# The maxima's parts copied once and spread over eight heads' rows by a DMA

### What is the reference?

```python
# L0, inside _L0_cond_ref
attn = softmax(einsum("bhid,bhjd->bhij", q, k) / sqrt(HD), axis=-1)
...
# L3, inside _attention
attn = jnp.einsum('blhd,bmhd->bhlm', q, k) / scale
p = jax.nn.softmax(attn, axis=-1)
```

### What does the change do?

ScalarE copies the 24x256 block once into a new tile `mrows` (one region for each half), waits for its own copy, and issues a DMA from its own queue that reads each row eight times and writes it into the eight heads' places of Qst. The turned scores wait for this DMA (`m_in`) in place of the copy (`m_cut`). TensorE's waits that free the PSUM bank stay on `m_cut`. Before a later copy, ScalarE waits for the earlier DMA out of the same region.

```diff
@@ class Heads
+        self.m_in = [s(f"m_in{hf}") for hf in range(2)]
@@ build
+        mrows = sb("mrows", [P, 2, S], BF16)
@@ turned
                 if h % 8 == 0:
-                    pe.wait_ge(a.m_cut, r.n * 2 + h // 8 + 1)
+                    pe.wait_ge(a.m_in[h // 8], r.n * 16 + 16)
@@ maxima_cut
                 act.wait_ge(a.mt_made, r.n * 2 + hf + 1)
-                go(Qst[r.par][QROWS:SROWS, 8 * hf:8 * hf + 8, :],
-                   ps[QROWS:SROWS, b, 0:S].unsqueeze(1).to_broadcast([MROWS, 8, S]), ACT.Copy).then_inc(a.m_cut, 1)
+                if r.past(1):
+                    act.wait_ge(a.m_in[hf], r.n * 16)
+                go(mrows[QROWS:SROWS, hf, :], ps[QROWS:SROWS, b, 0:S], ACT.Copy).then_inc(a.m_cut, 1)
+                act.wait_ge(a.m_cut, r.n * 2 + hf + 1)
+                act.dma_start(Qst[r.par][QROWS:SROWS, 8 * hf:8 * hf + 8, :],
+                              mrows[QROWS:SROWS, hf, :].unsqueeze(1).to_broadcast([MROWS, 8, S])).then_inc(a.m_in[hf], 16)
```

### What did one profiled run look like?

How to read it: one execution, slowest core, us unless ns; L and a number is a source line. 1 busy time by engine, 2 the same in 40 slices (tenths; PEclk the granted TensorE clock), 3 DMA queues, 4 the chain that set the end, 5 groups by cost and what they waited for, 6 DMA issues and landing times.

```text
span 1788.8 us, 31034 instructions
## 1 busy us (share of the span) xinstructions
PE 1629.7 (91%) x9842; PEld 1262.4 (71%) x9843; DVE 844.0 (47%) x1935; ACT 798.5 (45%) x1577; POOL 506.8 (28%) x829
## 2 busy tenths in 40 slices
PE   5789999999749999999999986899989999999998
PEld 4556666666428888888888864677767777777766
DVE  5578878888640000000000334556555555665543
ACT  3456666676512222222222325555545555555431
POOL 1235555555530000000000314444324333332000
PEclk7899999999969999999999998999999999999999
DMA  6565555565442122121222253333323333332100
GB/s 164 166 165 145 134 134 145 129 149 145 168 147 67 54 85 85 35 85 41 85 91 78 76 133 94 75 89 81 87 71 85 80 89 80 87 92 64 34 10 14
DMA packets 132651, 171.55 MB, mean 96 GB/s; under 512 B 15360, under 2 KB 108576, under 8 KB 131760
## 3 DMA queue, kind: packets, MB, share of 16 engines
q1 hardware_dynamic: 109728, 118.92, 26.1%
q0 software_dynamic: 12736, 41.43, 6.9%
q10 hardware_dynamic: 10064, 9.70, 1.6%
HBM read 108.37 MB, written 57.43 MB: 93 GB/s over the span
## 4 chain that ended last, share of the span: by engine, by line
PE 69%; DVE 6%; issue 6%; DMA 6%; ACT 3%; POOL 2%; SPq 2%; ACTq 0%; DVEq 0%; POOLq 0%
PE ps L1110 14%; PE ps L1162 12%; PE ps L1123 7%; PE ps L1242 6%; PE ps L1096 6%; PE ps L799 5%; PE ps L921 4%; PE ps L897 3%; PE ps L907 3%; PE ps L936 2%; PE ps L1222 2%; DMA xt<-in_xT 1%; PE ps L956 1%; DMA oT<-oT 1%; SPq L472 1%
## 5 line engine op out<-in xcount | busy, mean ns | idle before, releaser
L1646 DVE TENSOR_REDUCE mx<-ps 128x2 f32<-128x512 f32 x512 | 350.3, 690 | 153.6 <-PE ps L897 127.0
L1325 ACT ACTIVATE pr<-ps 128x512 f32<-128x512 f32 x512 | 298.2, 598 | 138.1 <-PE ps L907 120.6
L1162 PE MATMUL ps<-xnT,ew 128*128 128x256 f32 x1024 | 249.2, 388 | 23.2 <-issue 14.2
L1110 PE MATMUL ps<-hid,ew 128*128 128x256 f32 x1152 | 255.5, 380 | 2.0 <-ACT hid L1415 1.9
L1841 DVE TENSOR_TENSOR ey<-ps,eb 128x512 f32<-128x512 f32 x36 | 24.9, 692 | 472.6 <-PE ps L1123 472.6
L897 PE MATMUL ps<-Kst,Qst 96*128 96x256 bf16 x1024 | 203.3, 282 | 39.9 <-DMA Qst<-qk_parts 23.7
L1110 PEld LDWEIGHTS ps<-hid,ew 128*128 128x128 f32 x1152 | 216.0, 190 | 31.9 <-ACT hid L1415 3.9
L1162 PEld LDWEIGHTS ps<-xnT,ew 128*128 128x128 f32 x1024 | 186.8, 192 | 62.2 <-issue 25.0
L907 PE MATMUL ps<-Qst,Kst 120*128 120x256 bf16 x1024 | 199.4, 277 | 16.5 <-ACT pr L1325 14.9
L897 PEld LDWEIGHTS ps<-Kst,Qst 96*128 96x128 bf16 x1024 | 88.9, 100 | 126.6 <-DVE mx L1646 38.2
L1415 ACT ACTIVATE hid<-ps,c 128x256 f32<-128x256 f32 x144 | 59.5, 472 | 204.7 <-PE ps L1096 198.6
(11 more groups left out here) (262 smaller groups left out, 2203.6 us busy)
## 6 DMA issues: line engine op xcount, KB each, us to landing
qk_parts<-parts SPq DMA_DIRECT2D x64, 384.0 KB, 2.9
Kst<-qk_parts SPq DMA_DIRECT2D x64, 192.0 KB
Qst<-qk_parts SPq DMA_DIRECT2D x64, 192.0 KB
ex<-expert_in SPq DMA_DIRECT2D x37, 256.0 KB, 2.7
expert_out<-ey ACTq DMA_DIRECT2D x36, 256.0 KB, 2.1
Kst<-qk_parts SPq DMA_DIRECT2D x64, 128.0 KB
Qst<-qk_parts SPq DMA_DIRECT2D x64, 128.0 KB
ew<-in_W POOLq DMA_DIRECT2D x16, 512.0 KB, 6.1
```

The costliest lines, as they stand in the source:

```text
L1110: last = mm(bank(2 + m, 0), w2[:, k, m * P:m * P + P], hid[:, 0, k, :], start=k == 0, stop=k == MB - 1)
L1162: last = mm(bank(b, u), Wgu[:, k, lo:lo + P], n2T[:, k, :], start=k == 0, stop=k == KB - 1)
L1325: go(pr[:, h % 8, :, :].rearrange("p a s -> p (a s)"), bank(T_BANK + h % 2), ACT.Exp, scale=SCALE).then_inc(a.exp_done, 1)
L1646: v.reduce_max(mx[:, :, h], two(S_BANK + h % 2), axis=AX).then_inc(a.s_max, 1)
```

### How fast was the old version?

| what | value |
|---|---|
| time, median of 3 | 1790.55 us |
| profiled execution | 1790.33 us, its span 1788.8 us |
| TensorE busy | 1629.7 us (91%) |
| VectorE, ScalarE, GpSimd busy | 844.0, 798.5, 506.8 us |
| the copy into Qst (L1330) | x64, 119.7 us in all, 1870 ns each |
| TensorE matmuls idle until that copy ended | 6.5 us (L961, 13 times), 5.7 us (L1052, 15 times), 0.2 us (L944) |
| TensorE weight loads idle until it ended | 12.7 us (L961), 9.8 us (L1052) |
| matmuls of the turned scores (L907) idle until an exponential ended, whole kernel | 14.9 us |

### Did it help?

Slower: a run takes 1.5% more time than it did.

The changed kernel takes 1817.83 us (median of 4 runs, 1811.01 to 1819.15) against 1790.24 us of the kernel before (median of 4). The ratio is 1.0149, with a 95% interval of 1.0132 to 1.0166: 27 us slower, where 14 us faster was forecast. The profiled execution took 1811.01 us, its span is 1809.5 us.

What follows compares the result with a forecast made beforehand. TensorE was taken to bound the kernel where the change acts. From 1790.6 us, minus 15 (first attention), minus 1.5 (second), plus 2 (possible delay of oT's transfer), it predicted 1776 us, range 1763 to 1789.

Steps and rivals of the forecast that it cites:

- What bounds it, and where: TensorE bounds both attentions; about 15 us gained in some 14 rounds of the first, 1 to 2 us in the second.
- The copy's own cost: ScalarE's 24x256 copy costs about 0.42 us, taken from a pair of 128x256 activations in 0.84 us; the old copy took 1.87.
- The issue: ScalarE waits for its own copy and issues a DMA, 0.38 us; with copy and register work about 0.95 us.
- The gain of 15 us: First attention: 1.1 of TensorE's 1.9 us idle per round back in some 14 rounds, from earlier bank release and exponentials.
- The landing: The DMA lands 2.1 us and more after issue; turned scores need it 5 us or more later, so it should be hidden.
- the strongest way to the other side: DMA's 512-byte pieces queue behind stack loads; turned scores wait 1 us a round beyond the saving, 1800 us; slower given 0.09.

### Why was the prediction wrong?

**What bounds it, and where (right).** The prediction put the effect in the first attention, whose TensorE idles 22.5 of 300 us, and little in the second. That is where it came, though as a loss: in the profiled execution the first attention lost 21.3 us and the start of the second 2.4 us; the second's steady rounds gained 2.7 us, against 1 to 2 forecast for it.

**The copy's own cost (right).** The prediction put the copy of 24x256 at 0.42 us, and it took 0.38 us. TensorE's stalls behind the old copy (9.1 us between 150 and 450 us) went as forecast.

**The issue (mis-sized).** What the issue of the new DMA costs ScalarE was put at 0.38 us, from another DMA that ScalarE issues; this one, 24 rows read eight times each, takes 0.79 us. With the copy ScalarE is held 1.19 us, where 0.95 us was forecast, against 1.87 us before, so it gets 0.6 to 0.7 us back and not 0.9.

**The gain of 15 us (wrong).** The prediction added up the stalls that the copy ended and part of the waits for the exponentials, and took them as gained. With the copy shortened and no DMA at all, the kernel took 1787.7 us against 1790.1 us, a ratio of 0.9988 (0.9973 to 1.0004), so the gain is about 2 us and not told from none. In its profiled execution TensorE waited between 150 and 450 us for the DMAs that move rows within the attention's output tile oT 7.2 us in place of 0.9, and for VectorE's row maxima 5.8 in place of 2.5. That it came sooner to these products and a stall ahead of one was slack of the next is how these rows are read here; no run held one of the two waits back.

**The landing (the step that failed, and the main cause).** The prediction said that the DMA lands 2.1 us and more after its issue, is needed 5 us or more later, and so is hidden. Both figures failed. Undisturbed it does move its last piece 2.3 us after the issue; but for the first half of the heads it moved it 4.6 to 5.5 us after, in the first attention's steady rounds (ten, issued between 177 and 432 us). And TensorE came for it 3.7 to 4.5 us after the issue, not 5 us or more, and was released 5.1 to 6.4 us after. It waited for it 20.1 us between 150 and 450 us, and 30.5 us over the kernel. This wait is the larger part of the 27 us: with the same DMA sent to a spare tile and no wait for it the ratio to the kernel before fell from 1.0149 to 1.0041, by 19 us. With the DMA for the second half of the heads alone, so without the first half's wait, issue and traffic, it fell to 1.0017. What was left of the loss with nobody waiting is 7 us above the kernel before, and 9 us above the kernel with the short copy and no DMA: the DMA's issue and traffic together, which no run told apart.

**Why it lands late.** The prediction did name pieces that queue behind the stacks' loads (the DMAs that fill Qst and Kst), but as the strongest way to the other side, with 1 us a round beyond what is saved and 1800 us; it was that, at 1.8 us a round between 150 and 450 us and with nothing saved beside it. The stacks' loads for the next sequence are issued just ahead, 4 KB a row, and they aren't spread evenly: in a DMA of the second attention, followed piece by piece, two DMA engines still worked on them when the others were done, and the last 32 of its 192 pieces stood there. In the first attention the one issued at 204.34 us had ten of twelve engines done 3.9 us after its issue and the last two 5.5 and 6.0 us after. With four of the six loads into that half of the stacks left out, the last piece moved 2.3 to 2.8 us after the issue and the wait was gone between 150 and 450 us. That run took 1786.6 us, but it also moves less data, so its time doesn't price the wait. GpSimd's scatters of rows to the experts, which also were in flight, weren't the reason: issued earlier, they left the last piece at 4.5 to 5.8 us, and in the second attention, which has none, the DMA of the second half, issued behind that half's loads, is as late (4.3 to 5.7 us); nobody waits for it in those rounds, as it is needed seven heads later. That the unevenness comes from leading dimensions of 3 and 2 in K's loads fits the trace, where about 3 of 16 engines are busy in a stretch of them, but no run changed only that. The Trainium skill, page "DMA: Bandwidth & Descriptors", section "Rules for kernel authors", warns of it: a leading broadcast dimension of c copies keeps a DMA on at most c engines.

**What else was lost.** TensorE's clock was granted at 0.50 (1.2 in place of 2.4 GHz) for 3.4 us at each of three places between 150 and 450 us, where the kernel before has one. Two of the three followed the wait for the new DMA: there a projection took 2.83 and 3.10 us in place of 1.89. The third followed two waits for VectorE's maxima, and behind the other nine waits for the DMA the clock stayed at full. An estimate from these rows is 1.7 us for a stretch, so this is a small part of the loss.

### What carries over to other kernels?

A DMA in place of a broadcast copy has to be sized by when its last piece lands behind the loads issued ahead of it, on the busiest DMA engine, and not by its own time alone; look how evenly those loads are spread before you put a transfer with a deadline behind them. Take the time at which it is needed from a row too: here it was 3.7 to 4.5 us, where 5 us had been counted. A wait that a faster step removes is a gain only as far as the next wait of the same engine leaves room: ask which other engine or DMA the freed one meets next. An issue on a computing engine is work of that engine, and another DMA's issue need not have its size: 0.79 against 0.38 us here.

### What did the runs show of the hardware that was not expected?

- The issue of a DMA by ScalarE took 0.38 us for 128 rows of 2 KB (in pieces of 1 KB) and 0.79 us for 24 rows read eight times each.
- A DMA from one SBUF tile to another, 96 KB in 192 pieces of 512 bytes and with nothing else in flight, moved nothing for 1.45 us after the start of its issue, and everything in the next 0.9 us (issue at 1322.04 us).
- Of TensorE's eleven waits for the new DMA between 150 and 450 us, 1.2 to 2.6 us each, two were followed by 3.4 us at half the granted clock: one of 1.60 us with another of 0.75 us two us ahead of it, and one of 2.49 us. In the first case the next product took 0.94 us longer. Waits of 2.60 and 2.49 us in two other rounds weren't followed by it.
